# Experts that scatter their weighted outputs, folded input weights and two resident adjacency chunks in a graph network

## The diff under test

The attention's first two chunks of the count matrix, and the rows of s that go with them, are written to their on-chip place during the count stage, beside the store to DRAM. A token's row in the mixture carries two more columns, its number and its probability; each expert weights and cleans its own output and scatters it by token into a zeroed array y_dram, so that the mean network reads plain rows. The low part of the second expert weights goes from VectorE to GpSimd, in two passes, and the expert loop is unrolled. The mean network's weights are loaded during the mixture. W_in is multiplied into the first layer's W_agg and W_self (and b_in into its bias), so that the first layer takes the normalised rows themselves. The diff, cut to its core:

```diff
+RW = D + 2
+NOWHERE = 8192
...
+        room = io["a_chunk"][:].rearrange("p k b n -> p (k b n)").bitcast(BF16)
+        oh_q = room[:, 0:EP * NB].rearrange("p (e q) -> p e q", q=NB)
+        oh_w = room[:, EP * NB:EP * (2 * NB + 1)].rearrange("p (e w) -> p e w", w=NB + 1)
...
+                g.memset(keep["zeros"][:, :, 0:D], 0.0).then_inc(s_zero, 1)
+                g.memset(keep["zeros"][:, :, D:D + 1].bitcast(I32), NOWHERE).then_inc(s_zero, 1)
+                g.memset(keep["zeros"][:, :, D + 1:RW], 0.0).then_inc(s_zero, 1)
...
+                def store(jb, k):
+                    split_dma(sp, at_rows[jb], at[:, k, :], s_store[k])
+                    for q in range(2):
+                        first, w = ATT_FIRST[q] * B, ATT_SIZE[q] * B
+                        sp.dma_start(a_chunk[:, q, bass.ds(jb, 1), 0:w], at[:, k:k + 1, first:first + w]).then_inc(s_store[k], 16)
+
+                for q in range(2):
+                    first, w = ATT_FIRST[q] * B, ATT_SIZE[q] * B
+                    sp.dma_start(s_part[:, q, 0:w], bc(io["s_dram"][first:first + w], B, 0)).then_inc(s_sp, 16)
+                y_rows = io["y_dram"].rearrange("(p r) d -> p r d", p=B)
+                for r in range(0, NB, 8):
+                    n = min(8, NB - r)
+                    sp.dma_start(y_rows[:, r:r + n, :], keep["zeros"][0:B, 0:n, 0:D]).then_inc(s_sp, 16)
...
+ATT_SIZE = [3, 4, 3, 4, 3, 4, 4]
+ATT_FIRST = [sum(ATT_SIZE[:n]) for n in range(NC)]
...
-                    sp.dma_start(s_part[:, 0], bc(io["s_dram"][0:CN], B, 0)).then_inc(s_sl[0], 16)
-                    for i, sem in enumerate(s_first):
-                        js = slice(UN * i, UN * (i + 1))
-                        split_dma(sp, a_chunk[:, 0, js, :], at_v[:, js, 0:CN], sem)
-                    for c_ in range(1, NC):
+                    for c_ in range(2, NC):
                         k, at, w = c_ % 2, FIRST[c_] * B, SIZE[c_] * B
-                        if c_ >= 2:
-                            sp.wait_ge(s_e, GC * (c_ - 1))
+                        sp.wait_ge(s_e, GC * (c_ - 1))
...
-    def gather(self, pool):
-        for t in range(NB):
-            self.nc.gpsimd.indirect_dma_start(self.rows[:, t, :], None, self.io["ybuf_dram"][0:self.slots, :],
-                                              bass.IndirectOffsetOnAxis(ap=self.slot_out[:, t:t + 1], axis=0)).then_inc(self.s_g[t], 16)
-
-    def weigh(self, act, t):
-        act.wait_ge(self.s_g[t], 16)
-        self.nc.scalar.activation(self.rows[:, t, :], self.rows[:, t, :], ACT.Copy, scale=self.weight[:, t:t + 1]).then_inc(self.s_val, 1)
...
+    def load_weights(self, sp, io):
+
+        sp.dma_start(self.w_in[:], io["L1_gnn_W_in"].rearrange("(k p) f -> p k f", p=P)).then_inc(self.s_w, 16)
+        sp.dma_start(self.b_rows[0:KD], io["L1_gnn_b_in"].rearrange("(m p) -> m p", p=P)).then_inc(self.s_w, 16)
+        sp.dma_start(self.b_rows[KD:], io["L1_gnn_b_hid"].rearrange("l (m p) -> (l m) p", p=P)).then_inc(self.s_w, 16)
+        for n, name in enumerate(("L1_gnn_W_agg", "L1_gnn_W_self")):
+            for l in range(self.layers):
+                sp.dma_start(self.w_all[:, n * self.layers + l], io[name][l].rearrange("(k p) f -> p k f", p=P)).then_inc(self.s_w, 16)
+        sp.dma_start(self.w_all[:, 2 * self.layers], io["L1_gnn_W_out"].rearrange("(k p) f -> p k f", p=P)).then_inc(self.s_w, 16)
...
-                with engine.Fori(0, E // 2 - 1) as i:
-                    step(2 * i, 0, i, True, True)
-                    step(2 * i + 1, 1, i, True, True)
-                step(E - 2, 0, E // 2 - 1, True, False)
-                step(E - 1, 1, E // 2 - 1, False, False)
+                for e in range(E):
+                    step(e, e % 2, e // 2, e < E - 1, e < E - 2)
...
+                            sp.wait_ge(s_wlo, e - 1)
+                            sp.wait_ge(s_wl2, e - 1)
...
+                    def labels(e, k, r):
+
+                        pool.wait_ge(s_xe[k], 16 * (r + 1))
+                        g.tensor_copy(token[:, k, :], xe[:, k, :, D].bitcast(I32)).then_inc(s_meta, 1)
+                        g.tensor_copy(weight[:, k, :], xe[:, k, :, D + 1]).then_inc(s_meta, 1)
+
+                    def second_weights_lo(e, k):
+                        pool.wait_ge(s_whi, 2 * e + 2)
+                        g.tensor_scalar(w2[:, k], w2[:, k], scale[:, k, 1:2], None, ALU.mult).then_inc(s_w2s, 1)
+                        pool.wait_ge(s_w2s, e + 1)
+                        g.tensor_tensor(w2p[:, k, 1], w2[:, k], w2p[:, k, 0], ALU.subtract).then_inc(s_wl2, 1)
+
                     def step(e, k, r, one, two):
+                        if one:
+                            second_weights_lo(e + 1, 1 - k)
+                            labels(e + 1, 1 - k, r + k)
                         for m in range(MT):
                             pool.wait_ge(s_yo, C0 + MT * e + m + 1)
-                            pool.dma_start(ybuf[bass.ds(e * C + m * P, rows[m]), :], yo[0:rows[m], m, :]).then_inc(s_y[m], 16)
+                            ins = g.tensor_scalar(yo[:, m, :], yo[:, m, :], weight[:, k, m:m + 1], None, ALU.mult)
+                        ins.then_inc(s_val, 1)
+                        pool.wait_ge(s_num, e + 1)
+                        for m in range(MT):
+                            g.indirect_dma_start(io["y_dram"], bass.IndirectOffsetOnAxis(ap=token[0:rows[m], k, m:m + 1], axis=0),
+                                                 low[0:rows[m], m, :], None, bounds_check=N - 1,
+                                                 oob_is_err=False).then_inc(s_y[m], 16)
                         for m in range(MT):
                             pool.wait_ge(s_y[m], 16 * (e + 1))
...
+                    def weights_lo(e, k):
+                        dve.wait_ge(s_whi, 2 * e + 1)
+                        v.scalar_tensor_tensor(w1p[:, k, 1], w1[:, k], scale[:, k, 0:1], w1p[:, k, 0],
                                                ALU.mult, ALU.subtract).then_inc(s_wlo, 1)
+
+                    def numbers(e, k):
+
+                        dve.wait_ge(s_val, e + 1)
+                        dve.wait_ge(s_kept, e + 1)
+                        val = yo[:]
+                        v.tensor_scalar(finite[:], val, 0.0, 0.0, ALU.mult, ALU.is_equal)
+                        v.tensor_scalar(low[:], val, 0.0, -1e4, ALU.min, ALU.max)
+                        v.tensor_scalar(high[:], val, 0.0, 1e4, ALU.max, ALU.min).then_inc(s_low, 1)
+                        dve.wait_ge(s_low, 2 * e + 1)
+                        v.tensor_tensor(low[:], low[:], high[:], ALU.add).then_inc(s_low, 1)
+                        dve.wait_ge(s_low, 2 * e + 2)
+                        v.copy_predicated(low[:], finite[:], val).then_inc(s_num, 1)
...
+                            weights_lo(e + 1, 1 - k)
+                        dve.wait_ge(s_mm2, C0 + MT * e + 2)
+                        v.scalar_tensor_tensor(yo[:, 0:2, :], py[0][:], inv_y[:, k:k + 1], bc(b2[:, e, :], 2, 1),
+                                               ALU.mult, ALU.add).then_inc(s_yo, 2)
+                        if two:
+                            for n in range(2):
+                                largest(e + 2, k, r + 1, n)
                         dve.wait_ge(s_mm2, C0 + MT * (e + 1))
                         for m in range(2, MT):
                             v.scalar_tensor_tensor(yo[0:rows[m], m, :], py[1][0:rows[m], m - 2, :], inv_y[0:rows[m], k:k + 1],
                                                    b2[0:rows[m], e, :], ALU.mult, ALU.add).then_inc(s_yo, 1)
+                        numbers(e, k)
...
+                    y_rows = io["y_dram"].rearrange("(t p) d -> p t d", p=B)
+                    for g in range(GROUPS):
+                        split_dma(sp, tokens.back[:, group[g], :], y_rows[:, group[g], :], s_back[g])
 
                 @block.gpsimd
                 def _(pool):
-                    tokens.gather(pool)
-
-                    def second_part(t, u, first):
-                        pool.wait_ge(s_ft, 2 * t + 2)
-                        nc.gpsimd.tensor_tensor(h_t[:, 1, :, bass.ds(t * B, B)], hf[:, u, :, :], h_t[:, 0, :, bass.ds(t * B, B)],
-                                                ALU.subtract).then_inc(s_ht, 1)
-                    blocks(pool, second_part)
+                    for g in range(GROUPS):
+                        pool.wait_ge(s_back[g], 32)
+                        nc.gpsimd.tensor_tensor(X[:, group[g], :], X[:, group[g], :], tokens.back[:, group[g], :], ALU.add).then_inc(s_sum, 1)
...
+                    def columns_lo(t):
+                        dve.wait_ge(s_xhi, t + 1)
+                        v.scalar_tensor_tensor(h_t[:, 1, :, t * B:(t + 1) * B], norm.pt[t % UN % 3][:], X_SCALE, h_t[:, 0, :, t * B:(t + 1) * B],
+                                               ALU.mult, ALU.subtract).then_inc(s_xlo, 1)
...
+                    pe.wait_ge(s_wtc, 1)
+                    for n in range(2):
+                        for k in range(KD):
```

(88 more changed lines are left out.)

352 lines of the change are left out of this document (169 added, 183 removed).

## The computation

```python
N, D = 3125, 256          # nodes (tokens), features; 53,125 edges
x = x + gat(layernorm(x))         # graph attention
#   h = x @ W ; s = h @ a[:D] ; t = h @ a[D:] ; e = exp(-leaky_relu(s[src] + t[dst]))
#   relu(segment_sum(e * h[dst]) / segment_sum(e))
x = x + moe(layernorm(x))         # 8 experts, one per token, capacity 489, hidden 1024
#   idx, prb = argmax, max of softmax(x @ gate_w + gate_b) ; pos = rank of the token in its expert
#   ybuf = relu(buf @ w1 + b1) @ w2 + b2 ; y = ybuf[idx, pos] * (prb * (pos < C)) ; y = nan_to_num(y)
x = x + mean_gnn(layernorm(x))    # 3 layers
#   h = x @ W_in + b_in
#   h = relu(segment_sum(h[src]) / deg @ W_agg[l] + h @ W_self[l] + b_hid[l])   for l in 0..2
#   h @ W_out + b_out
x = x + shared_and_top2_mlp(layernorm(x))
```

## Baseline

| what | us |
|---|---|
| median of three runs | 1633.08 (1627.21 to 1633.55) |
| the profiled execution: time, span | 1631.97, 1630.4 |
| TensorE, VectorE, ScalarE, GpSimd busy | 1311.6, 861.2, 730.1, 163.9 |
| 620 to 780 us (experts): TensorE, VectorE, ScalarE, GpSimd busy | 159.46, 127.71, 117.59, 15.53 |
| 118 to 240 us (counts): TensorE, VectorE, ScalarE busy; DMA share | 106.01, 109.75, 114.78; 0.37 |
| 800 to 860 us (gathering): TensorE, VectorE, ScalarE, GpSimd busy | 17.97, 32.60, 19.09, 31.48 |
| the five cleaning passes of VectorE over 1,280 columns, one group | 0.832 + 0.817 + 0.958 + 1.484 + 1.582 |

### One profiled run, no edit

How to read it: one execution, slowest core, us unless ns; L and a number is a source line. 1 busy time by engine, 2 the same in 40 slices (tenths; PEclk the granted TensorE clock), 3 DMA queues, 4 the chain that set the end, 5 groups by cost and what they waited for, 6 DMA issues and landing times. The chain is left out here.

```text
span 1630.4 us, 26419 instructions
## 1 busy us (share of the span) xinstructions
PE 1311.6 (80%) x9443; PEld 966.8 (59%) x9443; DVE 861.2 (53%) x1569; ACT 730.1 (45%) x1102; POOL 163.9 (10%) x205
## 2 busy tenths in 40 slices
PE   2658886699997509999428489999999999975797
PEld 2438886699997505777317445555555555454465
DVE  8479894599994327887169302212212222246454
ACT  0538996688883207777238501111111100122574
POOL 1200000000001250111343400000000000021110
PEclk9978887799998558999768789999999999975898
DMA  7003444944700154431320386556556556310011
GB/s 199 16 1 97 134 134 141 186 100 69 153 11 2 49 176 142 154 136 43 92 55 1 63 169 128 103 116 134 108 105 135 120 104 124 77 37 2 15 35 35
DMA packets 131224, 150.82 MB, mean 93 GB/s; under 512 B 10624, under 2 KB 122574, under 8 KB 130380
## 3 DMA queue, kind: packets, MB, share of 16 engines
q1 hardware_dynamic: 122412, 139.02, 37.0%
q0 software_dynamic: 8736, 10.77, 2.3%
HBM read 115.81 MB, written 34.22 MB: 92 GB/s over the span
## 5 line engine op out<-in xcount | busy, mean ns | idle before, releaser
L1764 PE MATMUL pa<-a_chunk,parts 125*128 125x500 f16 (+1 forms) x2100 | 404.1, 353 | 27.5 <-DMA a_chunk<-AT_dram 24.4
L1764 PEld LDWEIGHTS pa<-a_chunk,parts 125*128 125x128 f16 x2100 | 204.7, 98 | 219.7 <-DMA a_chunk<-AT_dram 24.4
L1861 DVE TENSOR_TENSOR rows_all<-pa,dinv_all 128x500 f32<-128x500 f32 (+1 forms) x42 | 26.2, 623 | 290.3 <-PE pa L1764 290.3
L1837 ACT ACTIVATE rows_all<-rows_all,bias,inv_all 128x500 f32<-128x500 f32 (+1 forms) x42 | 29.6, 751 | 325.1 <-DVE rows_all L1870 325.1
L977 PE MATMUL acc<-h,e_hi 125*125 125x257 f16 x1250 | 145.6, 276 | 15.6 <-ACT e_hi L908 15.6
L977 PEld LDWEIGHTS acc<-h,e_hi 125*125 125x125 f16 x1250 | 140.8, 138 | 15.8 <-ACT e_hi L908 15.8
L707 ACT ACTIVATE ai<-count 125x500 f16<-125x500 f32 (+1 forms) x175 | 106.5, 775 | 27.1 <-PE count L748 26.8
L900 ACT ACTIVATE et<-s_part,t_bias 125x500 f32<-125x500 f32 (+1 forms) x175 | 101.0, 653 | 15.3 <-DMA s_part<-s_dram 12.9
L954 DVE SCALAR_TENSOR_TENSOR et<-et,a_chunk 125x2500 f32<-125x2500 f32 (+1 forms) x35 | 86.6, 2475 | 26.6 <-DMA a_chunk<-AT_dram 26.6
L908 ACT ACTIVATE e_hi<-et 125x2500 f16<-125x2500 f32 (+1 forms) x35 | 72.1, 2061 | 43.0 <-DVE et L954 22.6
L943 DVE TENSOR_TENSOR e_lo<-et,e_hi 125x2500 f16<-125x2500 f32 (+1 forms) x35 | 86.8, 2479 | 5.9 <-PE acc L984 3.5
(11 more groups left out here) (421 smaller groups left out, 2178.3 us busy)
## 6 DMA issues: line engine op xcount, KB each, us to landing
a_chunk<-AT_dram SPq DMA_DIRECT2D x16, 2734.4 KB
a_chunk<-AT_dram SPq DMA_DIRECT2D x11, 2050.8 KB
AT_dram<-at SPq DMA_DIRECT2D x25, 683.6 KB
w<-in_L_ffn_w SPq DMA_DIRECT2D x16, 1024.0 KB, 8.6
a_chunk<-AT_dram SPq DMA_DIRECT2D x16, 317.4 KB
buf_dram<-zeros SPq DMA_DIRECT2D x4, 1024.0 KB, 14.5
xe<-buf_dram SPq DMA_DIRECT2D x8, 512.0 KB
ybuf_dram<-yo POOLq DMA_DIRECT2D x24, 128.0 KB, 5.1
```

The source lines that it names most:

```text
L1764: mm = t_.matmul(pa[ch.k][m][:, 0:ch.nb * B], parts[l % 2][:, q, j, m * P:(m + 1) * P], a_chunk[:, ch.k, j, 0:ch.nb * B], start=(begin and ...
```

## Expected

The prediction saw serial joins and chains of waits change, with the long matmul stages keeping their work. Its terms, -10 + 2 + 32 + 9 - 57 = -24, took 1633 to 1609 us, range 1580 to 1638.

## Measured

The kernel now needs 1.6% more time.

The kernel with the change takes 1657.36 us (median of four runs, 1655.02 to 1658.73), the one before 1633.32 us: a ratio of 1.0155, 95% interval 1.0128 to 1.0182. It is slower by 24 to 25 us. The profiled execution took 1658.73 us, its span is 1657.0 us against 1630.4.

What follows compares the result with a forecast made beforehand.

Steps and rivals of the forecast that it cites:

- TensorE's second product would wait for VectorE, and VectorE for GpSimd: Experts: hidden layer's low parts start behind VectorE's cleaning, which follows GpSimd's weighting; period 25 us, seven times 4.5, +32 us.
- the two passes: Experts, GpSimd: scaling and subtraction for the next second weights' low part, both some 7.5 us, the subtraction alone 4.4.
- The old period: Experts before the change: TensorE busy 159.46 of 160 us, taken as some 20 us per expert.
- Resident chunks would start attention 10 us sooner: Attention start: with chunks and rows of s in place, TensorE's 15.6 us idle falls to a 6 us fill, -10 us.
- the count stage would lose 2: Count stage: moves more bytes but is bound by ScalarE and TensorE, +2 us.
- The tail of the last expert adds 9: After the last expert: cleaning, four scatters and their landing, +9 us.
- the head saves 57: Mean network's head: weights already there, plain loads, less ScalarE work; from the barrier 68 us instead of about 125, -57.
- Folding and scales: Mean network's head, from the barrier: 20 us of the 68 counted.
- the 25 blocks: Mean network's head: 43 us of the 68 counted, ScalarE's work per block falling from 2.9 to 1.4 us.
- The strongest way to the other side: Experts: GpSimd 12 us per second weight matrix, TensorE's clock halved, expert 32 us or more, kernel 1655; slower given 0.12.

## Looking back

### Why the prediction was wrong

The prediction was 1609 us (1580 to 1638), faster; the kernel takes 1657.36 us, slower by 1.55% (1.28 to 1.82).

**The main cause** is a loop in the experts that GpSimd and VectorE now close together. GpSimd makes the low part of the next expert's second weights (what the float16 high part leaves over) in two passes, 5.71 + 4.07 us, and then weights the rows, 3.6 us. VectorE stands still 7.5 us for that, cleans the output (nan_to_num, 4.4 us), and only then makes the low parts of the hidden layer, for which TensorE's second product and, in VectorE's order, the next weights' scales wait. The mean time per expert went from 21.9 to 27.9 us, 41.9 us over seven, and the last expert took 7.8 us longer too: 49.7 us. With that low part back on VectorE the kernel took 1626.8 us and 24.7 us per expert; with the cleaning left out (and VectorE waiting for the scatter to land instead), 1632.0 and 25.8; with both, 1599.1 and 21.8. So the two together are the whole of the loss in the experts, and each edit alone brings back a part of it (3.2 and 2.1 of the 6.0 us per expert). GpSimd's passes are harmless where VectorE waits for nothing behind them: the kernel before with these passes and an unrolled loop took 1630.0 us, against 1632.4 beside it.

Against the forecast the kernel is 50 us long: 9 us up to the first expert, 18 in the experts, 25 in the tail of the experts and the mean network's head. Step by step:

- *TensorE's second product would wait for VectorE, and VectorE for GpSimd.* Right in kind. The size was the step that failed here: the two passes were put at 7.5 us, the subtraction's 4.4 us from a row and the scaling's 3.1 us without one, and the weighting behind them at nothing. The subtraction measured 4.07 us, the scaling 5.71, the weighting 3.6. The expert was to rise by 4.5 us and rose by 7.3, from 21.7 to 29.0 in the steady ones; the sum had +32 us for seven experts and the eight lost 49.7. The old period was taken too short as well ("some 20 us", 160 us divided by eight, with not all of the eight experts inside those 160 us), and from 20 to the 25 us forecast is 5 us, not 4.5.
- *Resident chunks would start attention 10 us sooner, and the count stage would lose 2.* Wrong in net: 0.7 us were lost up to the first expert. TensorE's idle time ahead of attention was to fall from 15.6 to 6 us and stayed at 14.8, because the count stage's last stores and the barrier now hold ScalarE for 12.1 us where the row of s held it for 12.9. Attention won 12 us all the same, by a wait that the prediction did not name, VectorE's 14.4 us for the second chunk. They were given back by a stall of 12.6 us in the count stage, because the four stores of zeros held SyncE's queue for some 27 us and the first stores of count rows stood behind them. With these stores in the routing stage, from a source without gaps, the kernel took 1646.3 us, 11 us less, and the idle time was still 13.3 us. Up to the first expert 11.8 us were won then, where 8 were forecast; that the forecast came near is luck, as the mechanism that was named gave 2.3 us of it (15.6 - 13.3). The prediction had counted the bytes of the added copies and not the queue.
- *The tail of the last expert adds 9, the head saves 57: 48 together.* Right way, half the size: 23 us from TensorE's last expert product to the end of the head. The tail was as sized (9.9 us more up to the barrier). The head saved 33 us. Folding and scales were as sized (20 us; measured 881.7 - 860.6 = 21). The step that failed is the 25 blocks, put at 43 us: they took 64 (945.5 - 881.7), 12.2 to 12.6 for each five in the middle, although ScalarE's work did fall (31.5 us busy from 882 to 946). TensorE waited 26.6 us in weight loads for VectorE's low parts, VectorE 25.6 us for ScalarE's high parts, ScalarE 12.3 us for TensorE's turned rows. Read that way, three engines in lockstep take the sum of their links and not the longest. No run changed these blocks, so this cause is argued and not shown; TensorE's granted clock was also lower there, 0.71 from 882 to 946 us against 0.83 in the old head (840 to 922), and what that cost stays open.
- *The strongest way to the other side* had an expert at 32 us from GpSimd at 12 us a matrix and a clock that falls to half, and the kernel at 1655. The total came out near that, but by coincidence: GpSimd took 9.8 us a matrix, an expert 29.0, TensorE's granted clock was 0.91 from 640 to 760 us (1.00, the level of 2.4 GHz, before), and half of the 50 us lay in tail and head.

With the low part on VectorE, the zeros moved, and all of the computation kept, the kernel took 1614.7 us, 0.92% faster than before (0.68 to 1.16). That this is near the forecast of 1609 is no proof of its terms: up to the first expert 11.1 us were won (forecast 8), the seven intervals of the experts lost 19.4 (forecast 32), and tail and head together won 23.9 (forecast 48). Two misses of opposite sign nearly cancel.

### What to carry to other kernels

Before work is moved to an idle engine, write down that engine's whole queue and ask which other engine waits for something behind it: the same 9.8 us cost nothing in the kernel before, and here giving them back for one pass of 2.35 us on VectorE saved 3.2 us per expert on the average. Look for a loop over one iteration through the semaphores (here VectorE, ScalarE, GpSimd, VectorE) and add up its links; where the loop is the limit, the period is that sum (29.0 us here), and busy shares (VectorE 82.16 of 120 us, GpSimd 76.41) do not show it. And a store that nobody needs soon still occupies the queue that issues it: here four of them held it for 26.9 us, and work that was needed stood behind.

### What the runs showed of the hardware

VectorE and GpSimd held each other up. With the cleaning moved one expert later, beside GpSimd's passes, two VectorE passes over 1,024 float32 columns took 5.85 and 4.55 us instead of 0.69, and ended as GpSimd's passes ended; rewritten with two tensor inputs, one of them took 4.65 us and the sum of two tensors 4.98 instead of 1.22. With the cleaning left out it went both ways in one expert: a VectorE operation on 128x1 took 3.82 us instead of 0.16, and GpSimd's subtraction 9.03 instead of 4.07. With the passes in the kernel before, six low parts of VectorE took 7.43 us beside GpSimd's subtraction, where eight take 5.19 without it. VectorE's largest-value reductions kept their 2.28 us beside GpSimd's passes, and so did the outputs read from PSUM (0.75 us). In the head, two VectorE operations on 125x5 took 2.77 and 2.86 us in place of 0.16 to 0.17 while GpSimd added to x:

```profile
874.87 2.77 DVE L183 TENSOR_SCALAR n3mean<-n3mean 125x5 f32<-125x5 f32 x1
877.55 0.16 DVE L184 TENSOR_SCALAR n3var<-n3var 125x5 f32<-125x5 f32 x1
877.63 2.86 DVE L185 SCALAR_TENSOR_TENSOR n3dif<-n3dif 125x5 f32<-125x5 f32 x1
```

The Trainium skill, GPSIMD Engine Reference, section 1 (Specifications), says that GpSimd's interfaces to SBUF are shared with VectorE, with contention when VectorE runs in a two-port mode or reads two SBUF inputs. These traces fit that: of the operations that stood still, those of 4.65, 4.98, 3.82 us and the low parts read two tensors in SBUF, and the reductions and the reads from PSUM, which kept their length, read at most one. That the passes of 5.85 and 4.55 us, with one input, ran in a two-port mode is not shown; alone they took 0.69 us for 1,024 columns, against 1.22 with two inputs. Not every operation of these kinds stood still: the first cleaning pass beside GpSimd's scaling kept its 0.69 us, and in two-tensor form 1.22, and one at the seam between GpSimd's passes its 1.21. No run here isolates the port from other causes, and which operation of a pair gets through first stays open.

GpSimd's pass with a scalar per partition was slower than its pass over two tensors: 5.71 against 4.07 us for the same 2,048 columns. The first writes float32 and the second float16, and no run separates that from the number of inputs.

Four stores of zeros from a tile with gaps between its rows held SyncE's queue for 26.9 us; from a tile without gaps, in another stage, for 2.4 us.
